# Layer 3: the heads' maxima and inverse sums move from SBUF to a PSUM bank of their own, and TensorE's ring of banks goes from eight to seven

**Profile.** The page is one execution under the profiler, slowest core; times in us unless marked ns, Lnnn a source line. Parts: engine busy times, 40 slices in busy tenths (PEclk is TensorE's granted clock), DMA queues, the critical chain, the costliest instruction groups (busy, mean ns, idle before and its releaser), DMA issues. The chain is left out here.

```text
span 3659.7 us, 46312 instructions
## 1 busy us (share of the span) xinstructions
PE 3105.1 (85%) x14645; PEld 1866.1 (51%) x14645; DVE 2265.1 (62%) x6591; ACT 1341.7 (37%) x3038; POOL 1434.0 (39%) x995
## 2 busy tenths in 40 slices
PE   7848994877679997999999999699999568879996
PEld 4426663555445554444444445475666345445553
DVE  4579998888654442466666664522223488888884
ACT  4425552212246663334443443122332332333321
POOL 1436001454434443022222211133006688778881
PEclk9879997988889998999999998789999789989997
DMA  5566443222230000000000000312223100000000
GB/s 194 195 233 212 125 126 121 68 79 78 63 119 1 1 1 30 12 7 18 18 18 18 18 12 12 124 55 84 93 74 105 51 1 6 6 6 6 7 6 12
DMA packets 137946, 221.06 MB, mean 60 GB/s; under 512 B 12784, under 2 KB 106224, under 8 KB 136944
## 3 DMA queue, kind: packets, MB, share of 16 engines
q1 hardware_dynamic: 98896, 146.92, 12.1%
q0 software_dynamic: 18432, 50.36, 4.3%
q10 hardware_dynamic: 20384, 20.84, 1.7%
HBM read 107.45 MB, written 110.62 MB: 60 GB/s over the span
## 5 line engine op out<-in xcount | busy, mean ns | idle before, releaser
L2214 DVE CUSTOM_DVE_ANT_0 a_ps_s<-a_ps_s,a_hide_row,a_fmax 128x384 f32<-128x384 f32 (+3 forms) x512 | 249.4, 555 | 170.2 <-PE a_ps_s L1921 170.0
L3421 POOL TENSOR_TENSOR c_prod<-c_q,c_k 128x2048 f32<-128x2048 f32 x64 | 294.2, 4624 | 30.8 <-DVE c_y L3472 30.8
L2126 POOL TENSOR_SCALAR_AFFINE_SELECT a_probs<-a_probs 128x512 f32<-128x512 f32 x128 | 79.7, 635 | 565.6 <-ACT a_probs L2403 565.6
L3421 POOL TENSOR_TENSOR c_prod<-c_att,c_v 128x2048 f32<-128x2048 f32 x64 | 288.1, 4538 | 0.0
L1422 POOL TENSOR_TENSOR a_probs<-a_probs,a_causal 128x512 f32<-128x512 f32 (+1 forms) x96 | 157.4, 1651 | 215.5 <-ACT a_probs L1651 215.5
L3312 PE MATMUL c_side<-c_w_e,c_h2T 128*128 128x512 f32 x512 | 236.7, 621 | 0.0
L1651 ACT ACTIVATE a_probs<-a_ps_s 128x512 f32<-128x512 f32 (+1 forms) x384 | 170.8, 539 | 119.7 <-PE a_ps_s L1291 119.7
L2403 ACT ACTIVATE a_probs<-a_ps_s 128x512 f32<-128x512 f32 (+1 forms) x384 | 171.9, 539 | 91.1 <-PE a_ps_s L1943 90.6
L703 PE MATMUL p_side<-p_w_expert,p_sortedT 128*128 x636 | 175.4, 399 | 0.0
L3312 PEld LDWEIGHTS c_side<-c_w_e,c_h2T 128*128 128x128 f32 x512 | 102.5, 202 | 125.5 <-issue 125.2
L2782 POOL DMA_INDIRECT b_rows<-y_scratch,b_slot_int x64 | 62.9, 982 | 240.3 <-issue 240.3
(11 more groups left out here) (477 smaller groups left out, 7384.2 us busy)
## 6 DMA issues: line engine op xcount, KB each, us to landing
p_sorted_in<-sorted_scratch SPq DMA_DIRECT2D x39, 512.0 KB, 5.0
y_scratch<-p_y_out SPq DMA_DIRECT2D x39, 512.0 KB, 3.2
sorted_scratch<-all_zero ACTq DMA_DIRECT2D x1, 12160.0 KB, 57.7
sorted_scratch<-all_zero SPq DMA_DIRECT2D x1, 9088.0 KB, 30.4
b_sorted_in<-sorted_scratch SPq DMA_DIRECT2D x17, 512.0 KB, 4.5
y_scratch<-b_y_out SPq DMA_DIRECT2D x17, 512.0 KB, 3.2
sorted_scratch<-all_zero ACTq DMA_DIRECT2D x1, 8192.0 KB, 31.9
all_x_res<-x SPq DMA_DIRECT2D x8, 512.0 KB, 4.7
```

What stands on the lines that cost most here:

```text
L2214: last = nc.vector.tensor_tensor_reduce(out=there, in0=there, in1=hide_row[:, (TT - 1 - t) * P:], scale=HD ** -0.5, scalar=fmax[i % 2][:, ...
L3421: nc.gpsimd.tensor_tensor(out, left[:, heads].broadcast_to([P, HALF, HEADS, HD]), right.broadcast_to([P, HALF, HEADS, HD]), ALU.mult).then ...
```

**Old kernel.**

| | us |
|---|---|
| median of three runs | 3633.17 (3632.19, 3633.17, 3657.33) |
| the profiled execution, its own time | 3661.42 |
| its span, first to last instruction | 3659.70 |
| layer 3 in it, from about | 2840 to the end |

**Reference program.**

```python
h = _rmsnorm(x, gamma1)
q = (h @ Wq + bq).reshape(b, t, H, HD)                       # H = HD = 16
kv = ((h @ Wdown + bdown) @ Wup + bup).reshape(b, t, H, 2 * HD)
k, v = jnp.split(kv, 2, axis=-1)
att = jnp.einsum('bthd,btgd->bthg', q, k) / np.sqrt(HD)      # heads against heads, per token
att = jax.nn.softmax(att, axis=-1)
out = jnp.einsum('bthg,btgd->bthd', att, v).reshape(b, t, D)
x = x + (out @ Wo + bo)
h2 = _rmsnorm(x, gamma2)
gate = jax.nn.softmax(h2 @ Wg + bg, axis=-1)
combined = jnp.einsum('btd,edf,bte->btf', h2, We, gate)
```

**Change tried.** The two arrays are no longer SBUF tensors. A PSUM bank `head_stats` is set aside, and both are views of it: 64 columns for the maxima of the two halves, 64 for the inverse sums. The ring of TensorE's banks has seven instead of eight. The instructions, their order on every engine and their shapes stay as they are; only the addresses and, for TensorE, the fill whose reader it waits for are others.

```diff
-        att_max = room.sb("att_max", 2, 2 * HEADS)
-        att_inv = room.sb("att_inv", TT * HEADS)
...
-        side = Ring(room, "side", 8)
+        head_stats = room.ps("head_stats", T)
+        side = Ring(room, "side", 7)
+        att_max = head_stats[:, 0:4 * HEADS].rearrange("p (a h) -> p a h", a=2)
+        att_inv = head_stats[:, 4 * HEADS:(4 + TT) * HEADS]
...
-                nc.vector.tensor_reduce(att_inv[:], att[:].rearrange("p t (h g) -> p (t h) g", g=HEADS), AX.X,
+                nc.vector.tensor_reduce(att_inv, att[:].rearrange("p t (h g) -> p (t h) g", g=HEADS), AX.X,
                                         ALU.add).then_inc(soft_step, 1)
                 dve.wait_ge(soft_step, ONE + 6 * i + 5)
-                nc.vector.reciprocal(att_inv[:], att_inv[:]).then_inc(soft_step, 1)
+                nc.vector.reciprocal(att_inv, att_inv).then_inc(soft_step, 1)
...
-                nc.vector.tensor_tensor(yr, yr, att_inv[:].rearrange("p (h a) -> p h a", a=1)
+                nc.vector.tensor_tensor(yr, yr, att_inv.rearrange("p (h a) -> p h a", a=1)
                                         .broadcast_to([P, TT * HEADS, HD]), ALU.mult).then_inc(y_ready, 1)
```

**After the run.** New time over old: 0.9938, so faster.

The changed kernel takes 3615.09 us (median of five runs, 3611.39 to 3616.84) against 3633.17 for the kernel before in the same set (five runs, 3632.14 to 3657.33): a ratio of 0.9938, 95% interval 0.9915 to 0.9961, so 18.1 us in the medians. The forecast was near 3625 with a range of its own from 3617 to 3632, which the median misses by 2 us. The two profiled executions differ by more, 3661.42 - 3615.09 = 46.3 us, where the sum said 36.5.

A forecast was written before the change was run, and what follows sets the result against it. Long turns were bound by VectorE's subtraction held behind GpSimd's products, short ones by TensorE. Savings of 32.8, 1.0, 3.1 and 1.0 less 1.4 us gave 36.5, from 3661.42 to 3624.9 us; own range 3617 to 3632, 8 in 10 3592 to 3633.

The forecast's parts named there:

- three long turns: Layer 3 turns of 96.51, 96.09 and 95.84 us become floor turns of 85.2 us, saving 32.8 us.
- turn to batch 1: A 4.56 us subtraction there holds the output's copies on ScalarE; first output matmul to probabilities shortens by 3.1 us.
- behind the last batch's start: The last batch's 1.72 us subtraction, in VectorE's unbroken run towards the end, falls to 0.69 us, saving 1.0 us.
- The ring's +1.4: With seven banks the first output fill of batches 0 to 6 waits 0.2 us each; bounds 0 to 3.5 us.
- the floor of a turn: In short turns of layer 3 TensorE is the bound, so a turn takes some 85.2 us whatever VectorE does.
- The switch between long and short turns: Batch 4 left the long kind as its subtraction came 8.1 us after GpSimd's first product, batch 2's 6.8 us.
- Batch 0: Its subtraction takes 4.20 us, but GpSimd's next products are the bound; taken as nothing, bounds 0 and 3.5 us.
- The multiplication: L3498 with the inverses in PSUM takes 1.22 us each, 15 us less on VectorE, nothing on the path.
- The writes to PSUM: 32 writes of maxima and inverses: no difference taken, bounds a few hundredths of a us, covered by VectorE's slack.
- The spread elsewhere: Rival: layers 0 to 2 vary by 28 us, every run has three long turns; median 3596.7 us; chance 0.21.
- The operand in PSUM of no help: Rival: the subtraction is held by its other operand or its SBUF write; 3634.6 us; chance 0.06.
- The experts' banks: Rival: from the fifth expert on TensorE waits for banks VectorE frees, once per turn; 3643 us; chance 0.04.

The follow-up runs named there:

- before_1: The kernel before, unchanged, profiled once more as the first of three further looks; 3635.60, 3635.08 and 3635.64 us for the three.
- max_only: The changed kernel, but only the maxima lie in PSUM and the inverse sums stay in SBUF, ring of seven; median 3616.56 us, ratio 0.9940.
- inv_only: The changed kernel, but only the inverse sums lie in PSUM and the maxima stay in SBUF, ring of seven; median 3643.84 us, ratio 0.9958.
- the three executions of before: The kernel before, unchanged, profiled three more times to find a quick execution; 3635.60, 3635.08 and 3635.64 us.
- the one pair that was profiled: The kernel before with one-input passes for VectorE's subtraction and multiplication, with eight banks and with seven; medians 3610.82 and 3614.07 us.

**Why the prediction was right, and where it was not.**

**The mechanism held.** The subtraction's second operand in SBUF was held up behind GpSimd's products, in PSUM it is not: 686 ns in all 16, as taken from the least duration. The Trainium skill has this in "SBUF — State Buffer", section Who interferes with whom: a VectorE instruction with two SBUF inputs contends with GpSimd's reads of SBUF, and whoever issues second waits until the first has finished. The trace agrees that it blocks; the length differs, since one product takes 4.49 us and a subtraction took up to 11.92. The prediction's "which GpSimd does not give up between products" holds for the long turns only. In batch 4 the subtraction got in between two products: the four together took 18.36 us instead of batch 2's 17.84.

**The sum, term by term**, between the profiled executions: the span fell by 46.4 us, the forecast was 36.5.

| term | forecast | measured |
|---|---|---|
| three long turns | -32.8 | -37.5 (288.44 to 250.89) |
| turn from batch 4 | -1.0 | -1.9 |
| turns from batches 5 and 6 | 0 | -2.8 |
| turn to batch 1 | -3.1 | -3.5 |
| behind the last batch's start | -1.0 | -2.1 |
| ahead of batch 0 | 0 | +1.5 |

The ring's +1.4 is within these turns; isolated it is 2.9 to 3.3 us, inside its bounds of 0 to 3.5, but mostly through the clock of one turn and not as 0.2 us in each of seven. The wait of 2 us for a bank that the prediction saw in the last stretch, ahead of the wait for y, is there too: the first of these waits of layer 3 (after) is new, the second was 14.9.

```profile
PE c_side L3313 <- DVEq L3616: 2.5, 2, 2.1
PE c_side L3181 <- DVE c_y L3499: 12.5, 1, 12.5
```

**The step that failed is the floor of a turn**: "a turn has a floor of some 85.2 us, whatever VectorE does", from "None of these waits on L3482 or L3498". The wait of 1.05 us in the short turn was read as small, so TensorE was taken as the bound. It was small because the matmuls ahead of it were slow. The first four experts of that turn and the granted clock in their stretch, in the trace of before:

```profile
3376.36 9.83 PE L3312 MATMUL c_side<-c_w_e,c_h2T 128*128 128x512 f32 x16
...
3376.40:3386.20 9.80, 9.80 (x19) 4.26 (x20) 8.62 (x8) 5.81 (x24) 9.80 (x3) 0.72 0.00 0
```

and the clock after:

```profile
3166.10:3173.20 7.10, 7.10 (x20) 3.23 (x20) 7.00 (x7) 3.62 (x13) 7.10 (x3) 1.00 0.01 2
```

At 0.72, partly at the lower level of 1.2 GHz, the same 16 matmuls take 9.83 us; at full clock they take 7.11 and TensorE then waits 2.96. From the probabilities to the down projection it was 3388.11 - 3363.02 = 25.1 us before and is 3177.06 - 3154.25 = 22.8. That stretch is set by GpSimd's products, VectorE's sums, the subtraction, ScalarE's exponential and the copies of h1. Timelines of VectorE, GpSimd and ScalarE in the short turn show the subtraction on this path:

```profile
3378.46 1.87 DVE L3482 TENSOR_TENSOR c_att<-c_att,c_att_max 128x512 f32<-128x512 f32 x1
...
3379.71 4.99 POOL L3421 TENSOR_TENSOR c_prod<-c_att,c_v 128x2048 f32<-128x2048 f32 x1
...
3380.36 0.63 ACT L3834 ACTIVATE c_att<-c_att 128x512 f32<-128x512 f32 x1 [6.52 <-DVE c_att L3482]
```

The exponential starts 3380.36 - 3363.02 = 17.3 us after the probabilities. It does so in every turn without a long hold from batch 1 on, in all four profiles of the kernel before (17.2 to 17.3), though the subtraction starts 14.2 to 15.9 us after them: it waits for the end of the product that GpSimd has running. GpSimd's next product takes 4.99 us instead of some 4.5. After the change the exponential starts at 15.0 to 16.6. So the subtraction of 1 to 3 us was on the path in short turns as well, and TensorE's slower matmuls hid it. What slowed them is not shown.

This is also why the median fell by 18.1 us and not by 8. The quick executions have "one long turn or none", as forecast, but none of their turns was at a floor. In `before_1` the seven turns sum to 600.9 us, after the change to 578.1: 22.8 us less. Of these 3.5 lie in the first turn, 10.0 in the other six between the probabilities and the down projection, and 9.3 behind it. In five of these six turns the wait ahead of the down projection is 4.5 to 5.3 us, not 1.05, and the granted clock from there to the next probabilities is 0.93 to 0.97; in the sixth the wait is 2.04 us and the clock 1.00. One of the five waits with the stretch behind it, then that stretch in batch 3 after the change:

```profile
3098.76 3.75 PE L3253 MATMUL c_side<-c_h1T,c_w_down 128*128 128x512 f32 x4 [5.32 <-ACT c_h1T L3719]
...
3098.76:3161.85 63.09, 57.95 (x180) 32.09 (x181) 55.79 (x71) 18.76 (x44) 51.98 (x20) 0.96 0.02 9
...
3177.06:3237.27 60.21, 55.48 (x180) 31.07 (x180) 53.16 (x71) 18.86 (x44) 52.61 (x20) 0.99 0.02 9
```

The same four matmuls take 3.75 us behind a wait of 5.32 and 1.96 behind one of 2.96. So a late h1 cost its wait and, in these turns, more time at a lower granted clock behind it.

**Luck.** The median of 3615.09 us lies below the forecast's own range. It lies inside the wide one (3592 to 3633) only because that was stretched for the rival that the spread lies elsewhere, and this rival is refuted.

**The switch between long and short turns** was argued from the arrival, 6.8 us after GpSimd's first product held and 8.1 not. The pair at 7.27 and 7.28 us refutes it. What decides stays open.

**What was taken at nothing or too small.** *Batch 0* at 0: its subtraction lies in the turn to batch 1. That turn fell by 3.5 us, 3.0 of them from the first output matmul to the probabilities (the 3.1 of the sum; 16.5 us before, 2986.38 - 2972.97 = 13.4 after), so 0.5 us are left for batch 0. The time ahead of its probabilities rose by 1.5 us, but this start varies from 2906.9 to 2918.3 between profiled kernels, so it tells nothing. *The last batch's* subtraction at 1.0: it was held to the end of a product like the others, and the stretch fell by 2.1. *The multiplication* at nothing on the path: right by `max_only` once the subtraction is short; by itself it is not settled, as `inv_only` shows. *The writes to PSUM* at a few hundredths: some 9 ns more for the maxima (695 against 686), under VectorE's other work. The Trainium skill's "Perfetto Trace Analysis", section Optimizing Scalar/DVE Operations, gives about 60 ns of access overhead on SBUF for VectorE and 125 on PSUM. The difference of 65 ns is not seen on any of the five lines.

**The rivals.** The spread elsewhere: refuted by the three executions of before. The operand in PSUM of no help: refuted. The experts' banks: in the after profile TensorE waits for none of them in the seven turns, only the 2.5 us shown above behind the last batch's start, ahead of its wait for y; it takes a ring of six before every turn shows a price, 10 us in all.

**What to carry to other kernels.**

When one instruction's longest duration is many times its least, look for the engine that works the same memory, and move its small operand to PSUM if a bank can be spared; here that was worth more than the bank. Before a short wait is read as slack, look at the granted clock ahead of it: a slow stretch hides the wait behind it, and the chain that is really the bound shows only when the clock is back. And a move on ScalarE helps only up to the next thing that the same late engine owes.

**What the runs showed of the hardware that was not expected.**

- VectorE's instruction with two operands in SBUF can be passed over by several GpSimd products in a row: 16.48 us for one that takes 1.22 alone, nearly as long as the four products (17.80 us) that it met. At the same arrival (7.27 and 7.28 us) one took 11.12 us or 2.20. Executions of the kernel before spread over 45 us in one set of 13, those with the maxima in PSUM over 5.5 to 13.8 per set.
- TensorE's granted clock in the same turn is 0.95 with seven banks (0.94 in the changed kernel) and 0.98 with eight, though apart from the 0.26 us of its weight loads no wait for a bank shows there; it costs 1.82 us in the one pair that was profiled.
- VectorE's small results written to PSUM cost 8 ns (sum, 1217 against 1209) to 13 ns (reciprocal, 566 against 553) more than to SBUF.
